# One-head attention with scores grown from key differences and weighted sums in three rounded products; loop entries read earlier

**Trace summary.** One profiled execution on the slowest core, in us unless ns is written; L12 is line 12 of the kernel. 1 busy time (PEld: TensorE's weight loads), 2 busy tenths in 40 slices (PEclk: granted clock), 3 DMA queues, 4 the chain that ended last, 5 costly groups with the idle time before them and its releaser, 6 DMA issues. The chain is left out here.

```text
span 2500.0 us, 37953 instructions
## 1 busy us (share of the span) xinstructions
PE 2361.2 (94%) x12596; PEld 1238.0 (50%) x12596; DVE 1762.4 (70%) x3064; ACT 1508.7 (60%) x2061; POOL 1058.9 (42%) x925
## 2 busy tenths in 40 slices
PE   5899899998999999999999999999999999999996
PEld 3566587334444444444444444444444444444444
DVE  7533432676878887878878787877887878776663
ACT  0233333665777677677767776776677667765551
POOL 5100001002545544544554455545544545547880
PEclk8899899998999999999999999999999999999998
DMA  1000012451000000000000000000000000000002
GB/s 67 1 0 0 27 44 73 182 192 36 18 14 12 18 22 18 12 26 14 14 16 22 18 12 18 22 14 16 14 26 14 15 15 22 17 16 22 21 8 84
DMA packets 81745, 74.91 MB, mean 30 GB/s; under 512 B 4856, under 2 KB 65048, under 8 KB 81184
## 3 DMA queue, kind: packets, MB, share of 16 engines
q1 hardware_dynamic: 81568, 72.67, 8.8%
HBM read 41.71 MB, written 30.95 MB: 29 GB/s over the span
## 5 line engine op out<-in xcount | busy, mean ns | idle before, releaser
L1244 POOL TENSOR_TENSOR den<-den,p_ring 128x416 f32<-128x416 f32 (+1 forms) x800 | 972.8, 1219 | 842.8 <-ACT p_ring L1405 842.8
L1405 ACT ACTIVATE p_ring<-banks_d 128x1024 f32<-128x1024 f32 (+1 forms) x816 | 827.9, 1023 | 140.1 <-PE banks_d L1265 111.4
L1513 DVE TENSOR_TENSOR den<-den,p_ring 128x608 f32<-128x608 f32 (+1 forms) x800 | 855.1, 1074 | 40.4 <-ACT p_ring L1405 36.2
L1279 PE MATMUL banks_d<-p_ring,v 128*64 128x512 f32 (+1 forms) x3264 | 827.9, 610 | 0.0
L1489 DVE CUSTOM_DVE_ANT_0 rise<-banks_d,rise 128x512 f32<-128x512 f32 x672 | 462.6, 688 | 255.9 <-PE banks_d L1302 255.2
L1415 ACT ACTIVATE rise<-banks_d 128x512 f32<-128x512 f32 x672 | 401.5, 597 | 258.3 <-PE banks_d L1302 258.3
L1265 PE MATMUL banks_d<-q,kk 64*128 64x512 f32 x3264 | 539.2, 403 | 0.0
L1265 PEld LDWEIGHTS banks_d<-q,kk 64*128 64x128 f32 x3264 | 309.2, 185 | 91.0 <-ACT p_ring L1405 28.4
L1279 PEld LDWEIGHTS banks_d<-p_ring,v 128*64 128x64 f32 (+1 forms) x3264 | 183.1, 135 | 323.6 <-issue 239.7
L1302 PE MATMUL banks_d<-ahead,q 64*128 64x512 f32 x1344 | 307.8, 441 | 29.4 <-DVE maxbuf L1489 21.5
L1265 PE MATMUL banks_d<-q,kl 64*128 64x512 f32 x1632 | 332.8, 392 | 0.0
(11 more groups left out here) (230 smaller groups left out, 1929.2 us busy)
## 6 DMA issues: line engine op xcount, KB each, us to landing
v_scratch<-v_stage SPq DMA_DIRECT2D x100, 256.0 KB, 2.0
v<-v_scratch SPq DMA_DIRECT2D x96, 256.0 KB
o_scratch<-o_raw SPq DMA_DIRECT2D x8, 512.0 KB, 4.0
o_all<-o_scratch SPq DMA_DIRECT2D x8, 512.0 KB, 7.4
up<-in_c_fc SPq DMA_DIRECT2D x8, 256.0 KB, 2.7
down<-in_c_proj SPq DMA_DIRECT2D x8, 256.0 KB, 3.0
ctxT<-in_ctxT SPq DMA_DIRECT2D x1, 1602.0 KB, 11.3
ctxT<-in_ctxT SPq DMA_DIRECT2D x1, 1600.0 KB, 7.8
```

The costliest lines, as they stand in the source:

```text
L1244: pool.tensor_tensor(acc, acc, new, ALU.add).then_inc(den_pool, 1)
L1279: last = pe.matmul(o_banks[rows, h, :], v[0:keys, ci % VRING, t % 4, rows], p_ring[0:keys, G % RING, head * BANK:(head + 1) * BANK], start ...
L1405: act.activation(p_ring[0:keys, G % RING, :].rearrange("p (b n) -> p b n", b=2), s_banks[0:keys, 2 * h:2 * h + 2, :], ACT.Exp, scale=scale ...
L1513: dve.tensor_tensor(acc, acc, new, ALU.add).then_inc(den_vector, 1)
```

**Starting point.**

| what | value |
|---|---|
| median time | 2502.83 us |
| the profiled execution's own time | 2501.78 us |
| its span | 2500.0 us |
| TensorE busy | 2361.2 us (94%) |
| VectorE, ScalarE, GpSimd busy | 1762.4, 1508.7, 1058.9 us |
| 90 to 297 us (one head): TensorE, VectorE, ScalarE busy | 205.70, 74.27, 81.84 us of 207; granted clock 1.00 |
| 620 to 2450 us (many heads): TensorE, VectorE, ScalarE busy | 1773.77, 1429.34, 1255.33 us of 1830; granted clock 1.00 |

**Computes.**

```python
def _L0_xattn_ref(k, v, q, Wk, Wv, bv, Wq, bq, Wo, bo):       # one head of 128
    kp = jnp.einsum('bsd,ed->bse', k, Wk)
    vp = jnp.einsum('bsd,ed->bse', v, Wv) + bv
    qp = jnp.einsum('bsd,ed->bse', q, Wq) + bq
    probs = jax.nn.softmax(jnp.einsum('bqd,bkd->bqk', qp, kp) * scale, axis=-1)
    return jnp.einsum('bqd,ed->bqe', jnp.einsum('bqk,bkd->bqd', probs, vp), Wo) + bo
...
x = x + _L0_xattn_ref(ctx_1024, ctx_1024, _layernorm(x, axis=-1), ...)
x = x + _L0_ffn_ref(_layernorm(x, axis=-1), ...)              # 8 experts, top 2
x = x + _L1_xattn_ref(_layernorm(x, axis=-1), ctx_1024, ...)  # 16 heads of 64
x = x + _L1_ffn_ref(_layernorm(x, axis=-1), ...)
```

**Modification.** In the one-head stage the loop is written out instead of run as a hardware loop. Scores stay in one pair of banks for the whole stage: the shift is put in once, and each tile adds the product of the queries with the difference between its keys and those of the tile 128 rows earlier (`dc_hi`, `dc_lo`, which the stage before already made for the many heads). Keys and values are projected per chunk of four tiles. Values and probabilities are both split into a rounded part and a rest, and the weighted sum is three rounded products. For this ScalarE takes each exponential twice, once rounded and once in full, and VectorE subtracts them. GpSimd's copies go. In the many-heads loop ScalarE reads the third entry before the second exponential of a tile, and VectorE reads the third entry and the tail before the second addition to the denominator.

```diff
@@ attention_one_head
-        s_banks = core.psum("s_banks0", [P, 2, NQ], ctx)
+        s_banks = core.psum("s_banks0", [P, NQ], ctx)
-        aux = core.psum("aux0", [P, 2, BANK], ctx)
+        aux = core.psum("aux0", [P, 2, 2, BANK], ctx)
...
+            def project(c):
...
+                for j, (w, x) in enumerate(((wk_hi, g.dc_hi), (wk_hi, g.dc_lo), (wk_lo, g.dc_hi))):
+                    last = pe.matmul(aux[:, c % 2, 0, 0:width], w[:, :], x[:, at:at + width], start=(j == 0), stop=(j == 2))
                 last.then_inc(kv_psum, 1)
+                for t in value_tiles(c):
+                    i, m = t % 4, keys_of(t)
+                    last = pe.matmul(aux[0:m, c % 2, 1, i * P:(i + 1) * P], g.ctxT[:, t * P:t * P + m], g.wvT[:, :],
+                                     start=True, stop=True)
+                last.then_inc(kv_psum, 1)
+
+            def scores(t, h):
+                c, col = t // 4, (t % 4) * P
+                if t > 0:
+                    pe.wait_ge(p_ready, 2 * t - 1 + h)
+                if t % 4 == 0:
+                    pe.wait_ge(k_lo_ready, c + 1)
+                if t == 0:
+                    pe.matmul(s_banks[:, half(h)], g.one_row[:, :], g.shift[:, half(h)], start=True, stop=False,
+                              skip_group_check=True)
+                for k_part, q_part in ((k_hi, g.q_hi), (k_hi, g.q_lo), (k_lo, g.q_hi)):
+                    last = pe.matmul(s_banks[:, half(h)], k_part[:, c % 2, col:col + P], q_part[:, half(h)],
+                                     start=False, stop=False, skip_group_check=True)
+                last.then_inc(s_ready, 1)
+
+            def weighted(t):
+                c, col, m = t // 4, (t % 4) * P, keys_of(t)
+                pe.wait_ge(p_ready, 2 * t + 2)
...
+                parts = ((v_hi, p_hi, PRING), (v_lo, p_hi, PRING), (v_hi, p_lo, 2))
+                for j, (v_part, p_part, ring) in enumerate(parts):
+                    if j == 2:
+                        pe.wait_ge(lo_ready, 2 * t + 2)
                     for h in range(HALVES):
...
+            for t in range(TILES + 1):
+                if t < TILES:
+                    for h in range(HALVES):
+                        scores(t + 1, h)
+                if t % 4 == 1 and t // 4 < CHUNKS:
+                    project(t // 4 + 1)
+                weighted(t)
...
+            def exp(t, h):
...
+                act.activation(p_hi[0:m, t % PRING, half(h)], s_banks[0:m, half(h)], ACT.Exp, scale=scale)
...
+                act.activation(p_full[0:m, t % 2, half(h)], s_banks[0:m, half(h)], ACT.Exp, scale=scale).then_inc(p_ready, 1)
...
+            def low_probs(t):
...
+                    dve.tensor_tensor(p_lo[0:m, t % 2, half(h)], p_full[0:m, t % 2, half(h)],
+                                      p_hi[0:m, t % PRING, half(h)].bitcast(F32), ALU.subtract).then_inc(lo_ready, 1)
...
@@ many_heads, ScalarE
                         if h == 0:
                             keep_rise(p + 1, second)
-                    keep_rise(p + 1, third)
+                            keep_rise(p + 1, third)
@@ many_heads, VectorE
                     larger(p + 1, second)
+                    larger(p + 1, third)
+                    work = side_work(p, t)
+                    if work is not None and work[0] == "tail":
+                        reduce_last(p + 1, work[2])
                     gather(p, 2 * t + 1)
                     if t == 4 * CHUNKS and p + 1 < PAIRS:
                         shift_by(p + 1)
-                    larger(p + 1, third)
-                    work = side_work(p, t)
                     if work is not None:
-                        if work[0] == "tail":
-                            reduce_last(p + 1, work[2])
```

More of the change, by code:

```diff
@@ L40 @@
 V_STAGE = 5
+PRING = 3
 V_EARLY = 18
@@ L282, in attention_one_head @@
     with ExitStack() as ctx:
[L283 to L286, removed]
+        wk_hi, wk_lo = core.sb("wk0T_hi", [P, P], F32R, ctx), core.sb("wk0T_lo", [P, P], F32R, ctx)
+        k_hi, k_lo = core.sb("k_hi0", [P, 2, BANK], F32R, ctx), core.sb("k_lo0", [P, 2, BANK], F32R, ctx)
+        v_hi, v_lo = core.sb("v_hi0", [P, 2, BANK], F32R, ctx), core.sb("v_lo0", [P, 2, BANK], F32R, ctx)
+        p_hi, p_lo = core.sb("p_hi0", [P, PRING, NQ], F32R, ctx), core.sb("p_lo0", [P, 2, NQ], F32R, ctx)
+        p_full = core.sb("p_full0", [P, 2, NQ], ctx=ctx)
         den = core.sb("den0", [P, NQ], ctx=ctx)
@@ L289, in attention_one_head @@
         bv_wide, bias = core.sb("bv_wide0", [P, P], ctx=ctx), core.sb("bias0", [P, P], ctx=ctx)
-        s_banks = core.psum("s_banks0", [P, 2, NQ], ctx)
+        s_banks = core.psum("s_banks0", [P, NQ], ctx)
         o_banks = core.psum("o_banks0", [P, NQ], ctx)
-        aux = core.psum("aux0", [P, 2, BANK], ctx)
-        staged, kv_psum = core.sem("staged0"), core.sem("kv_psum0")
-        k_hi_ready, k_lo_ready, v_ready = core.sem("k_hi_ready0"), core.sem("k_lo_ready0"), core.sem("v_ready0")
@@ L295, in attention_one_head @@
[L295 to L298, removed]
-        block = ctx.enter_context(nc.Block())
[L301 to L315, removed]
+        aux = core.psum("aux0", [P, 2, 2, BANK], ctx)
@@ new lines, in attention_one_head @@
+        names = ("w_rounded0", "w_split0", "kv_psum0", "k_hi_ready0", "k_lo_ready0", "v_hi_ready0", "v_lo_ready0", "s_ready0",
+                 "p_ready0", "lo_ready0", "pv_done0", "den_done0", "den_psum0", "bv_ready0", "bias_psum0", "o_ready0",
+                 "out_psum0", "chained_b")
+        (w_rounded, w_split, kv_psum, k_hi_ready, k_lo_ready, v_hi_ready, v_lo_ready, s_ready, p_ready, lo_ready, pv_done,
+         den_done, den_psum, bv_ready, bias_psum, o_ready, out_psum, chained) = (core.sem(n) for n in names)
@@ L317, in _, with keys_of, half, value_tiles @@
+        block = ctx.enter_context(nc.Block())
+        def keys_of(t):
+            return P if t < TILES else TAIL
+        def half(h):
+            return slice(h * BANK, (h + 1) * BANK)
+        def value_tiles(c):
+            return range(4 * c, min(4 * c + 4, TILES + 1))
         @block.tensor
         def _(pe):
[L319 to L326, removed]
-                last.then_inc(kv_psum, 1)
@@ L329, in scores @@
[L329 to L336, removed]
-                    for h in range(HALVES):
-                        last = pe.matmul(s_banks[:, i % 2, h * BANK:(h + 1) * BANK], k_part,
-                                         q_part[:, h * BANK:(h + 1) * BANK], start=(j == 0), stop=(j == 3))
-                last.then_inc(s_ready, 1)
@@ L342, in weighted @@
[L342 to L349, removed]
+            def project(c):
+                width = chunk_width(c)
+                if c >= 2:
+                    pe.wait_ge(k_lo_ready, c - 1)
+                    pe.wait_ge(v_lo_ready, c - 1)
+                at = c * BANK
+                for j, (w, x) in enumerate(((wk_hi, g.dc_hi), (wk_hi, g.dc_lo), (wk_lo, g.dc_hi))):
+                    last = pe.matmul(aux[:, c % 2, 0, 0:width], w[:, :], x[:, at:at + width], start=(j == 0), stop=(j == 2))
+                last.then_inc(kv_psum, 1)
+                for t in value_tiles(c):
[3 more added lines that the diff above has]
+                last.then_inc(kv_psum, 1)
@@ new lines, in weighted @@
+            def weighted(t):
+                c, col, m = t // 4, (t % 4) * P, keys_of(t)
+                pe.wait_ge(p_ready, 2 * t + 2)
+                if t % 4 == 0:
+                    pe.wait_ge(v_lo_ready, c + 1)
+                parts = ((v_hi, p_hi, PRING), (v_lo, p_hi, PRING), (v_hi, p_lo, 2))
+                for j, (v_part, p_part, ring) in enumerate(parts):
+                    if j == 2:
+                        pe.wait_ge(lo_ready, 2 * t + 2)
+                    for h in range(HALVES):
+                        last = pe.matmul(o_banks[:, half(h)], v_part[0:m, c % 2, col:col + P],
+                                         p_part[0:m, t % ring, half(h)], start=(t == 0 and j == 0),
+                                         stop=(t == TILES and j == 2), skip_group_check=True)
@@ L350, in weighted @@
                 last.then_inc(pv_done, 1)
             pe.wait_ge(g.later_in, 16 * len(g.later_loads))
+            pe.wait_ge(w_split, 1)
+            project(0)
             for h in range(HALVES):
[L354 to L370, removed]
+                scores(0, h)
+            for t in range(TILES + 1):
[5 more added lines that the diff above has]
+                weighted(t)
@@ L371, in _ @@
+            pe.wait_ge(den_done, TILES + 1)
             for t in range(QT):
-                last = pe.matmul(aux[:, 0, t:t + 1], den[:, t * P:(t + 1) * P], g.ones[:, 0:1], start=True, stop=True)
+                last = pe.matmul(aux[:, 0, 0, t:t + 1], den[:, t * P:(t + 1) * P], g.ones[:, 0:1], start=True, stop=True)
             last.then_inc(den_psum, 1)
             pe.wait_ge(bv_ready, 1)
-            pe.matmul(aux[:, 1, 0:P], bv_wide[:, :], g.woT[:, :], start=True, stop=True).then_inc(bias_psum, 1)
```

(82 more changed lines are left out.)

**Outcome.** Faster: a run takes 3.0% less time than it did.

The changed kernel takes 2425.88 us (median of 4 runs, 2424.23 to 2433.05) against 2501.7 us for the kernel before in the same comparison; the ratio is 0.9702, with a 95% interval of 0.9677 to 0.9727. The profiled execution has a span of 2424.4 us against 2500.0.

What follows compares the result with a forecast made beforehand. TensorE was taken to bound the one-head stage and to be near full in the many-heads loop. 2502.8 - 39 (stage) - 25 (loop) = 2439 us; predicted 2438 us, range 2418 to 2460.

Steps and rivals of the forecast that it cites:

- Both terms of the sum: One-head stage and many-heads loop: savings of 39 us and 25 us, taken from 2502.8 us.
- TensorE bounds the one-head stage: One-head stage: TensorE never waits long, its work taking 16.06 us per four tiles before the change and 12.9 after.
- A weighted sum of three rounded products is cheaper than one in fp32: One-head stage: rounded products replace four-byte weighted ones, six weighted products a tile at 0.235 us each.
- The stage's sum: One-head stage: about 40 us less over 12.75 groups of four tiles, longer start taking 1 or 2 back; 39 counted.
- the term for four tiles: One-head stage: 11.28 for products, 0.71 for keys, about 0.9 for values, making 12.9 us against 16.06.
- The single score buffer and the doubled exponentials would be hidden, but closely: One-head stage: ScalarE's exponentials 2.4 us, VectorE about 2.5 us a tile, below TensorE's 3.2; staggered halves hide the buffer.
- TensorE's waits in the loop would go: Many-heads loop: earlier maxima free the score bank sooner, against waits of 21.2 us (third entry) and 18.3 us (tail).
- The step that was mis-sized: Many-heads loop: the postponed sum on VectorE delays the next maximum, so a little over half the waits counts, 25 us.

**Why the prediction was right.**

- The total: 2438 us was predicted (2418 to 2460), 2425.88 us was measured. Both terms of the sum came out larger than counted (39 us for the one-head stage, 25 for the loop), so no two errors made up for each other. The main cause of the 76 us is work taken off TensorE in the one-head stage, and the second an earlier release of the score bank in the many-heads loop. With the old number and form of products put into the new stage the kernel took 2476.1 us, which leaves 26 us for the loop and 50 for the stage by the medians; in the profiles the loop gained 34.4 us and the stage 42.7. The two divisions differ in part by the clock: the same loop lasted 1822.8 to 1826.7 us in four profiled runs, and in its first 15 us the granted clock was 0.77 in the changed kernel and 0.59 in the run with the old products.
- TensorE bounds the one-head stage, and dropped products are paid out in full: right. The stage with the old products took 213.9 us, the old stage 213.7, the new one 171.0. Putting one rounded product back for each half tile cost the stage 26.4 us; putting the weighted sum back into two fp32 products cost it 20.2.
- A weighted sum of three rounded products is cheaper than one in fp32, although there are three of them: right. In the changed kernel six rounded products of 512 columns take 1.36 us in a tile (0.227 each), and the tile with two fp32 products in their place took 0.39 us more. The Trainium skill, page FP8 and Floating Point Precision, section TensorE Precision Notes, gives true fp32 four passes through the array. The trace agrees roughly: two fp32 products then take 1.36 + 0.39 = 1.75 us, 0.87 each, 3.9 times the 0.227 of a rounded one.
- The stage's sum was 39 us and the profile shows 42.7: the term for four tiles was taken as 12.9 us, from 0.235 a product, and measured 12.49, at 0.227. In the kernel with the third entry put back behind the sum, which has the same stage and whose first 10 us of it ran at the full clock, the stage lasted 168.5 us, 45 less than the old one.
- The single score buffer and the doubled exponentials would be hidden, but closely: right. ScalarE still waits 40 us for scores in the stage; VectorE is busy 2.59 of the 2.72 us of a tile and waits 6.7 us in all.
- TensorE's waits in the loop would go: right. The wait for the third entry's maximum fell from 21.2 to 1.1 us and the one for the tail's from 18.3 to none. Putting the third entry back behind the sum, on both engines, made the kernel 21 us slower by the ratios, 24 by the medians; the reading of the tail put back alone cost 6 us by the ratios, 10 by the medians, which is not clear of the noise.
- The step that was mis-sized: "the postponed sum then delays the next maximum, so I count a little over half, 25 us" of the 39.5 us of waits. The loop gained 34.4 us in the profiles of the two kernels and 26 to 30.5 in the comparison with the old products. No row gave the share that the prediction took; it was a guess. In the trace the next maximum is hardly delayed: TensorE waits 1.1 us in all for the third entries' maxima. With ScalarE's exponential moved too, GpSimd, which adds what the exponential gives, starts after VectorE's sum, and that sum takes 0.79 us where it took 1.28 beside GpSimd. The prediction had not used ScalarE's move. That this is what saved the gain is not shown: with ScalarE's move alone put back, a chunk of keys with a tail took as long (17.71 against 17.76 us), and the 6 us that it cost elsewhere by the trace are within the noise of the times.
- What was given back is somewhere else, at the start of each pair of heads, where TensorE now waits 1.1 us, seven times. VectorE makes the shift for the next pair (3.95 us, as before), then a sum, then the rest of the keys that TensorE needs (`kl`). The sum between them takes 1.66 us instead of 0.78, for GpSimd's addition now starts ahead of it and not behind it. The profile names no releaser ("issue"), but TensorE's product starts at 1472.47, 0.09 us after the rest of the keys is done. This holds in all eight profiled kernels: at the seven starts of a pair in each, TensorE waited 1.0 to 1.5 us wherever the sum took 1.65 us, and nowhere that it took 0.78. With the reading of the tail alone put back behind VectorE's sum, six of the seven waits were gone. The timeline of the kernel before at such a place, then of the changed one (start, us):

```profile
1532.67 0.78 DVE L1513 TENSOR_TENSOR den<-den,p_ring 128x608 f32<-128x608 f32 x1
1532.85 3.11 POOL L1244 TENSOR_TENSOR den<-den,p_ring 4x416 f32<-4x416 f32 x2 [1.85 <-ACT p_ring L1405]
```

```profile
1466.24 3.95 DVE L1085 TENSOR_TENSOR minus<-ident,negmax 128x512 fp32r<-128x512 f32 x4
...
1469.94 2.75 POOL L1271 TENSOR_TENSOR den<-den,p_ring 4x416 f32<-4x416 f32 x2 [1.50 <-ACT p_ring L1432]
1470.12 1.66 DVE L1540 TENSOR_TENSOR den<-den,p_ring 128x608 f32<-128x608 f32 x1
...
1471.70 0.68 DVE L1504 TENSOR_TENSOR kl<-banks_d,kk 128x512 fp32r<-128x512 f32 x1
...
1472.47 0.70 PE L1286 MATMUL banks_d<-minus,ones_r 128*128 128x512 f32 x2 [1.10 <-issue]
```

**What to carry to other kernels.**

Where TensorE runs without a gap, count its passes first: a score that grows by the difference of its keys needs no product for the shift, and three rounded products cost less than one in fp32, as long as the engines that split and round stay under its pace. When two operations stand in one engine's queue, put the one that releases a shared bank ahead of the one that nobody waits for, and read the gain from the wait that it ends. Look also at which other engine will then run beside the postponed operation: here that decided whether a sum took 0.78 or 1.66 us.

**What was not expected of the hardware.**

- VectorE's addition of 608 columns took 0.79 us when GpSimd was idle and 1.26 to 1.28 us beside GpSimd's addition. The Trainium skill, page SBUF — State Buffer, section Who interferes with whom, says that a VectorE instruction with two inputs in SBUF contends with a GpSimd instruction that reads SBUF. The trace agrees with its 0.79 and 1.26 us. In two of the places shown, the sum that began during GpSimd's addition ended 0.64 to 0.65 us after it (1209.29 and 1209.93; 1162.75 and 1163.40), so what it lost is about the time until GpSimd was done.
- The same code at the head of the one-head stage ran at two clocks. From 90 to 100 us the granted clock was 0.83 in the changed kernel, that is for a part of it 1.2 GHz instead of 2.4, and 1.00 in the run with the third entry put back behind the sum, which has the same stage. The stage lasted 171.0 us in the one and 259.0 - 90.5 = 168.5 us in the other. TensorE had waited about 2 us in both just before, for the split of the weights.
- A rounded product of 512 columns had a pace of 0.227 us in the new stage (2.72 / 12) and 0.231 with the product of zeros in between (3.24 / 14), at a granted clock of 1.00 in both. The product of zeros is not what makes these 2%: with the weighted sum in fp32, without such a product, five score products took 185.62 - 184.46 = 1.16 us, 0.232 each. The cause stays open.
